# Preparation in 18 slots per image, rims separate from expansion, large loads in 4096-byte pieces

### What does this kernel compute?

```python
# x: (16, 512, 64, 64) f32; K = 7
# layer 0: the image makes its own depthwise 7x7 filter
g = groupnorm(x)                                              # 32 groups
key = softmax(einsum('bchw,oc->bohw', g, K_w) + K_b, over pixels)   # 49 maps ("logits")
filters = einsum('bcn,bnk->bck', g, key)                      # 49 taps per channel ("gather")
filters = conv0_w @ filters + conv0_b                         # 512 x 512
filters = relu(layernorm(filters over channels and taps) * ln_w + ln_b)
filters = conv1_w @ filters + conv1_b
x = x + depthwise_conv(g, filters, pad=3)
# layer 1: spectral product on the first and last 64 channels, others only add 0
g = groupnorm(x)
X = fft2(g); Y[:, :64] = X[:, :64] * weights1; Y[:, -64:] = X[:, -64:] * weights2
x = x + real(ifft2(Y))
```

### What does the change do?

An image has 18 slots in place of 16, and its filter is ready after 30 slots in place of 26 (25 for the last image). Layer norm and `conv1` of an image stand 3 or 2 slots later, behind the next image's logits; `fil_stats` stands behind `next_stats1` and the next image's statistics. Of the 64 convolution steps 21 are then in preparation, 13 in forward, 30 in mix; the steps of the last image's block are numbers 24 to 27, as before, which now stand at forward places 3 to 6 in place of 0 to 3. `rims` runs up to 4 steps ahead of the step done and no longer waits for `expand`. The copies have their own slots (`COPY_AT`), where the image is loaded and its rims are known. The loads of `xt` (images and spectral weights) are cut into 4096-byte pieces.

```diff
+PIECE = 4096
-PERIOD, SPAN = 16, 26
+PERIOD, SPAN, LAST_SOONER = 18, 30, 5
 START = [PERIOD * _b for _b in range(IMGS)]
 READY = [_s + SPAN for _s in START]
-CONV_AT = (1, 11, 12, 13, 14, 15)
-LAST_CONV_AT = (16, 18, 20, 21, 23, 24, 25)
-SHIFT_FROM = START[-1] + 11
+READY[-1] -= LAST_SOONER
+RIMMED = [_s + 6 for _s in START]
+CONV_AT = (1, 13, 14, 15, 16, 17)
+COPY_AT = (2, 3, 4, 13, 14, 15)
+LAST_CONV_AT = (13, 14, 17, 18, 20, 21, 22, 23, 24)
+SHIFT_FROM = START[-1] + 13
...
-         11: ["gather3", "total"], 12: ["taps"], 13: ["conv0"], 17: ["ln_mean"], 19: ["ln_var"], 22: ["conv1"],
-         25: ["bias_fold"]}
+         11: ["gather3", "total"], 12: ["taps"], 13: ["conv0"], 20: ["ln_mean"], 21: ["ln_var"], 24: ["conv1"],
+         28: ["bias_fold"]}
...
-          10: ["turn3", "weigh"], 11: ["total", "next_stats0"], 13: ["next_stats1"], 15: ["fil_stats"],
-          18: ["ln_mean"], 19: ["ln_var"], 20: ["ln_relu"], 26: ["bias_out"]}
+          10: ["turn3", "weigh"], 11: ["total"], 12: ["next_stats0"], 14: ["next_stats1"],
+          20: ["fil_stats", "ln_mean"], 22: ["ln_var"], 23: ["ln_relu"], 28: ["bias_out"]}
...
-        eng.dma_start(self.weights[kx % WRING], self.wts[kx]).then_inc(self.w_in[kx % WRING], 16)
+        eng.dma_start(self.weights[kx % WRING], self.wts[kx], max_dma_last_dim=PIECE).then_inc(self.w_in[kx % WRING], 16)
...
-            eng.dma_start(xt[:, slot], x_pix[b, slot - first]).then_inc(x_in[slot], 16)
+            eng.dma_start(xt[:, slot], x_pix[b, slot - first], max_dma_last_dim=PIECE).then_inc(x_in[slot], 16)
...
+        def pieces_at(s, table, pieces):
+            found = []
+            for b in reversed(range(IMGS)):
+                at = s - START[b]
+                if b == IMGS - 1 and at >= 15:
+                    at += LAST_SOONER
+                found += [(pieces[name], b) for name in table.get(at, ())]
+            return found
+        def known_steps(s, since):
+            return next((i for i, k in enumerate(ORDER) if since[STEPS[k][0]] > s), NSTEP) - 1
...
-            def ahead(n):
-                conv.rims(pool, n)
-                conv.expand(pool, n)
...
+                conv.upto("rim", min(done + XR, known_steps(s, RIMMED)), lambda m: conv.rims(pool, m))
+                conv.upto("expand", min(done + EXPAND_AHEAD, known_steps(s, READY)), lambda m: conv.expand(pool, m))
...
+                if n is not None:
+                    conv.upto("copy", n, both_copies)
+                    conv.evacuate(act, n)
+                    done = n
+                if s >= SHIFT_FROM:
+                    conv.upto("copy", min(done + COPY_AHEAD, known_steps(s, RIMMED)), both_copies)
+                elif s % PERIOD in COPY_AT:
+                    conv.upto("copy", min(done + XR, conv.next["copy"], known_steps(s, RIMMED)), both_copies)
```

More of the change, by code:

```diff
@@ L98, in order_steps @@
     for s in range(READY[-1] + 1):
-        free = s - START[-1] in LAST_CONV_AT if s >= START[-1] + PERIOD else s % PERIOD in CONV_AT
+        free = s - START[-1] in LAST_CONV_AT if s >= START[-1] + CONV_AT[1] else s % PERIOD in CONV_AT
         if len(order) % GSTEPS == 0:
@@ L115 @@
 BLOCK_DONE = [1 + max(ORDER.index(FIRST[_b] + _i) for _i in range(BLOCK_STEPS)) for _b in range(IMGS)]
-ACT_SHIFTS = 2 + sum(n is not None for n in SLOT_STEP[:SHIFT_FROM])
-PE_AT = {0: ["mean"], 1: ["var"], 2: ["logits0"], 3: ["logits1"], 4: ["logits2"], 5: ["logits3", "rims", "logit_bias"],
+ACT_SHIFTS = sum(n is not None for n in SLOT_STEP[:SHIFT_FROM])
+PE_AT = {0: ["mean"], 1: ["var"], 2: ["logits0"], 3: ["logits1"], 4: ["logits2"], 5: ["logits3", "logit_bias", "rims"],
          7: ["peer_max", "eturn0", "eturn1"], 8: ["gather0", "eturn2"], 9: ["gather1", "eturn3"], 10: ["gather2"],
-         11: ["gather3", "total"], 12: ["taps"], 13: ["conv0"], 17: ["ln_mean"], 19: ["ln_var"], 22: ["conv1"],
-         25: ["bias_fold"]}
@@ L125 @@
-DVE_AT = {0: ["stats2", "sum_means", "group_mean"], 1: ["group_var"], 2: ["means_by_tile"], 3: ["early_stats"],
-          5: ["logit_bias", "rims"], 6: ["logit_max"], 7: ["turn0", "peer_max"], 8: ["turn1"], 9: ["turn2"],
-          10: ["turn3", "weigh"], 11: ["total", "next_stats0"], 13: ["next_stats1"], 15: ["fil_stats"],
-          18: ["ln_mean"], 19: ["ln_var"], 20: ["ln_relu"], 26: ["bias_out"]}
-ACT_AT = {1: ["root"], 6: ["exp"], 7: ["eturn0", "eturn1"], 8: ["eturn2", "peer_exp", "image0"], 9: ["eturn3", "image1"],
-          10: ["image2"], 11: ["normalise", "early_image"], 12: ["taps"], 14: ["conv0"], 19: ["ln_root"], 22: ["conv1"]}
@@ L131 @@
-POOL_AT = {23: ["band_fill"]}
-SP_AT = {2: ["spectral0", "spectral1"], 24: ["band_out"], 25: ["bands_in"], 26: ["spectral2"]}
+         11: ["gather3", "total"], 12: ["taps"], 13: ["conv0"], 20: ["ln_mean"], 21: ["ln_var"], 24: ["conv1"],
+         28: ["bias_fold"]}
+DVE_AT = {0: ["stats2", "sum_means", "group_mean"], 1: ["group_var"], 2: ["means_by_tile"], 3: ["early_stats0"],
+          4: ["early_stats1"], 5: ["logit_max", "rims"], 7: ["turn0", "peer_max"], 8: ["turn1"], 9: ["turn2"],
+          10: ["turn3", "weigh"], 11: ["total"], 12: ["next_stats0"], 14: ["next_stats1"],
+          20: ["fil_stats", "ln_mean"], 22: ["ln_var"], 23: ["ln_relu"], 28: ["bias_out"]}
@@ L133 @@
+ACT_AT = {0: ["root"], 6: ["exp"], 7: ["eturn0", "eturn1"], 8: ["eturn2", "peer_exp", "image0"], 9: ["eturn3", "image1"],
+          10: ["image2"], 11: ["early_image"], 12: ["normalise", "taps"], 14: ["conv0"], 22: ["ln_root"], 24: ["conv1"]}
+POOL_AT = {25: ["band_fill"]}
+SP_AT = {2: ["spectral0", "spectral1"], 26: ["band_out"], 27: ["bands_in"], 29: ["spectral2"]}
 UNITS = HW // P
@@ L544, in _ @@
             conv.upto("load", XR - 1, lambda m: conv.load(sp, m))
-            schedule(step, pieces, SP_AT)
+            for s, n in enumerate(SLOT_STEP):
+                step(n, pieces_at(s, SP_AT, pieces))
         @block.gpsimd
@@ L578, in band_fill @@
                                             turn_mask[:, q // TPAIRS:q // TPAIRS + 1], None, ALU.mult).then_inc(p_bias_sel, 1)
-            def step(n, work):
-                for piece, b in work:
+            done = -1
+            for s, n in enumerate(SLOT_STEP):
+                done = done if n is None else n
+                for piece, b in pieces_at(s, POOL_AT, {"band_fill": band_fill}):
                     piece(b)
-            schedule(step, {"band_fill": band_fill}, POOL_AT, ("expand", EXPAND_AHEAD, ahead))
+                conv.upto("rim", min(done + XR, known_steps(s, RIMMED)), lambda m: conv.rims(pool, m))
+                conv.upto("expand", min(done + EXPAND_AHEAD, known_steps(s, READY)), lambda m: conv.expand(pool, m))
         @block.scalar
@@ L663, in _, with both_copies @@
                 pieces[f"image{m}"] = lambda b, m=m: next_image(b, m)
[L665 to L671, removed]
+            def both_copies(m):
                 conv.copy(act, m)
@@ L678, in _ @@
                 act.dma_start(dst[:], src).then_inc(dense_in, 16)
-            schedule(step, pieces, ACT_AT, ("copy", COPY_AHEAD, ahead))
+            done = -1
+            for s, n in enumerate(SLOT_STEP):
+                for piece, b in pieces_at(s, ACT_AT, pieces):
+                    piece(b)
+                if n is not None:
[6 more added lines that the diff above has]
+                    conv.upto("copy", min(done + XR, conv.next["copy"], known_steps(s, RIMMED)), both_copies)
         @block.vector
@@ L692, in settle, with stats_of @@
                 dve.wait_ge(dve_step, steps[0])
-            def stats_of(b, slot):
+            def stats_of(b, slot, groups=range(CG)):
                 dve.wait_ge(x_in[slot], 16 * x_loads(b, slot))
                 block = x[:, slot].rearrange("p i h c n -> p (i h) c n")
-                for c in range(CG):
+                for c in groups:
                     done(v.bn_stats(stats[:, slot, c].rearrange("p e t -> p (e t)"), block[:, :, c, :]))
@@ L767, in rims @@
                               ).then_inc(conv.rims_set, 1)
[L769 to L772, removed]
             def logit_max(b):
@@ L777, in logit_max @@
                 done(v.tensor_reduce(zmax[:], z_ps[:].rearrange("p a n -> p (a n)"), AX.X, ALU.max))
+                dve.wait_ge(pe_step["rims"], b + 1)
+                done(v.tensor_tensor(zbias[:], kb2[:], zb_ps, ALU.subtract))
                 settle()
@@ L850, in stats_of_next, with early_stats @@
                 if b + 1 < IMGS:
-                    stats_of(b + 1, kept_slot(b + 1) if slot is None else slot)
-            pieces = {f.__name__: f for f in (sum_means, group_mean, group_var, means_by_tile, rims, logit_bias, logit_max,
+                    stats_of(b + 1, slot)
+            def early_stats(b, half):
+                if b + 1 < IMGS:
+                    stats_of(b + 1, kept_slot(b + 1), range(CG // 2 * half, CG // 2 * (half + 1)))
+            pieces = {f.__name__: f for f in (sum_means, group_mean, group_var, means_by_tile, rims, logit_max,
```

(34 more changed lines are left out.)

### Where does the old version spend its time?

The page is one execution under the profiler, slowest core; times in us unless marked ns, Lnnn a source line. Parts: engine busy times, 40 slices in busy tenths (PEclk is TensorE's granted clock), DMA queues, the critical chain, the costliest instruction groups (busy, mean ns, idle before and its releaser), DMA issues. The chain is left out here.

```text
span 948.0 us, 21180 instructions; the slowest of 8 cores (927.1 to 948.0 us)
## 1 busy us (share of the span) xinstructions
PE 582.6 (61%) x9250; PEld 367.3 (39%) x9250; DVE 389.7 (41%) x756; ACT 329.7 (35%) x425; POOL 256.7 (27%) x430
## 2 busy tenths in 40 slices
PE   0178597358975994772283483563656775656645
PEld 0044372234642542350162361542334543434535
DVE  3749857125844270351521713232322321432216
ACT  0101122485237044652273472242423531433110
POOL 4000001540213024753342543214141322531000
PEclk9998578578786886666597695876777878789879
DMA  8936307741392658526557557978888999899749
GB/s 268 281 85 223 133 1 239 174 132 37 89 281 75 115 159 198 149 85 142 94 161 176 146 166 209 300 263 268 249 279 238 303 309 292 275 291 310 276 95 289
DMA packets 142989, 186.22 MB, mean 196 GB/s; under 512 B 106608, under 2 KB 124784, under 8 KB 133552
## 3 DMA queue, kind: packets, MB, share of 16 engines
q1 hardware_dynamic: 133536, 85.16, 35.2%
q10 hardware_dynamic: 9360, 99.70, 31.8%
HBM read 152.32 MB, written 32.51 MB: 195 GB/s over the span
## 5 line engine op out<-in xcount | busy, mean ns | idle before, releaser
L327 PE MATMUL conv_ps<-xs,ws 128*32 128x256 f32 x2048 | 172.5, 490 | 73.7 <-issue 18.7
L284 ACT COPY xs<-xs 32x2512 f32<-32x2512 f32 x64 | 146.5, 2289 | 122.0 <-POOL xs L260 114.1
L303 DVE COPY xs<-xs 64x2504 f32<-64x2504 f32 x50 | 82.0, 1641 | 247.4 <-ACT xs L284 247.3
L327 PEld LDWEIGHTS conv_ps<-xs,ws 128*32 128x32 f32 x2048 | 74.4, 135 | 156.0 <-issue 94.6
L275 POOL TENSOR_TENSOR ws<-bands,ch_mask 128x256 f32<-128x256 f32 x128 | 90.3, 722 | 95.4 <-DMA bands<-band 95.4
L1453 PE MATMUL m_ps<-xt,xr 128*32 128x64 f32 x4224 | 83.1, 241 | 43.2 <-issue 40.9
L1453 PEld LDWEIGHTS m_ps<-xt,xr 128*32 128x32 f32 x4224 | 76.7, 125 | 55.0 <-issue 52.8
L252 POOL COPY xs<-rim 32x144 f32<-32x144 f32 x64 | 22.8, 356 | 261.8 <-DMA xs<-in_x_steps 261.8
L699 DVE BATCH_NORM_STATS2 stats<-xt 128x6 f32<-128x256 f32 x256 | 84.9, 410 | 20.7 <-DMA xt<-in_x_pix 20.7
L787 DVE STREAM_TRANSPOSE xt<-xt 128x1024 f32<-128x1024 f32 x64 | 73.0, 1206 | 0.0
L295 ACT ACTIVATE stage<-conv_ps,cbias 128x256 f32<-128x256 f32 x128 | 53.9, 474 | 38.4 <-PE conv_ps L327 37.5
(11 more groups left out here) (132 smaller groups left out, 668.9 us busy)
## 6 DMA issues: line engine op xcount, KB each, us to landing
xt<-in_wts ACTq DMA_DIRECT2D x31, 2048.0 KB, 11.4
xt<-in_x_pix ACTq DMA_DIRECT2D x11, 2048.0 KB, 13.3
xs<-in_x_steps SPq DMA_DIRECT2D x64, 315.0 KB, 5.5
y_rest<-stage SPq DMA_DIRECT2D x48, 256.0 KB, 5.5
xt<-in_x_pix SPq DMA_DIRECT2D x5, 2048.0 KB, 20.0
bands<-band SPq DMA_DIRECT2D x128, 64.0 KB, 4.3
spec<-xh SPq DMA_DIRECT2D x2, 2112.0 KB, 8.8
y_blk<-stage SPq DMA_DIRECT2D x16, 256.0 KB, 3.5
```

The source lines that it names most:

```text
L284: self.nc.scalar.copy(self.xs[QP:2 * QP, n % XR, :, 0:ERUN - 1], self.xs[0:QP, n % XR, :, 1:ERUN]).then_inc(self.copied, 1)
L303: self.nc.vector.tensor_copy(self.xs[2 * QP:4 * QP, n % XR, :, 0:ERUN - 2], self.xs[0:2 * QP, n % XR, :, 2:ERUN]).then_inc(self.shifted, 1)
L327: ins = self.nc.tensor.matmul(self.ps[n % 2][QP * q:QP * (q + 1), part], lhs, rhs, start=s == 0, stop=s == 1)
```

### What were the times without the change?

| what | before |
|---|---|
| median of 3 runs | 945.27 us |
| profiled execution, own time | 949.84 us |
| its span, slowest core | 948.0 us (cores 927.1 to 948.0) |
| TensorE busy | 582.6 us (61%) |
| VectorE busy | 389.7 us (41%) |
| ScalarE busy | 329.7 us (35%) |
| GpSimd busy | 256.7 us (27%) |
| moved by DMA | 186.22 MB, 196 GB/s over the span |

### Faster or slower?

Run time went up by 2.3%.

The changed kernel took 966.08 us (median of 4 runs, 963.78 to 974.59) against 947.93 us for the kernel before (median of 4): ratio 1.0231, 95% interval 1.0122 to 1.034. It is slower; whether by more than 2% the interval leaves open.

The account below looks back on a forecast made before the run. Preparation was taken to be bound by waits (GpSimd for filter bands, ScalarE's copies behind rims), not by one full engine. Saving 42 us there, less 10 in mix and 5 in forward, nets 27 us: 917 us, range 890 to 941.

Parts of the forecast that it names:

- Preparation shortens by about 42 us: Preparation: two periods save 26 us and the last image's tail 16 us, about 42 us together.
- Three steps of a period go at 3 us in place of 5.5, and the first copy's late start goes: 13 us in each of two periods: Preparation: rims and copies worked ahead save 7.5 us, the first copy's start some 5 us, per period; 26 us in two.
- The tail has three steps fewer, 16 us: Last image's tail in preparation: three steps fewer, at 5.5 us each, save 16 us.
- Smaller pieces should let the bands through sooner: Preparation: smaller load pieces let filter bands through image loads sooner; no separate size given.
- Three more steps cost mix 10 us: Mix: three more steps at 2.3 us each cost 7 us, perhaps 10 with the bands' small packets.
- the late block costs forward 5 us: Forward: the last image's block, done only right before its statistics, exposes its store and reload, about 5 us.
- The rival named ahead: Preparation saves only three moved steps, 16 us; TensorE's order and image loads bind it; pieces slow mix's weights; about 943 us.

### Why was the prediction wrong?

The prediction was 917 us (890 to 941), a gain of 27 us (from 945.27 us that gives 918): 42 us saved in preparation, 15 us given back in forward and mix. Measured were 966.08 us, ratio 1.0231.

**The main cause, overlooked.** The change moves VectorE's layer-norm relu behind the next image's logit max and, for the last image, behind the shifted copy of a convolution step. The prediction did not price this; it treated the new slots of layer norm as free. With the relu alone put back, the changed kernel took 941.74 us, ratio 0.9972 (0.9946 to 0.9997), where it had 1.0231. With the relu alone moved late, the old kernel took 967.3 us, ratio 1.0229 (1.018 to 1.0279). So the relu explains the whole loss, and about half of the 49 us between forecast and measurement. The other half is that the rest of the change gained 0.3% in place of the 3% forecast; the points below tell why.

Two costs make up the relu's. In three images the 128 x 128 products of `conv1`, the last product of an image's filter, started only behind logit max and relu, and TensorE's next work for the new image stood behind them: 9.5 us from the softmax's exponent to that work in place of 3.9 to 5.4, 14.8 us together. In the last image VectorE waited 14.14 us in a copy with the relu behind it; moving the relu ahead shortened the tail, here from TensorE's next work after the exponent to the band store, by 9.5 us. VectorE has one program, so a chain of eight short operations waits for whatever is ahead of it. The Trainium skill (Perfetto Trace Analysis, "Tensor Engine Instruction (MATMUL, LD_WEIGHTS)") says that ScalarE, VectorE and GpSimd are strict FIFO. The trace agrees: the reciprocal starts at 402.25, right behind the copy that ends at 402.22, though the root that it reads had been written at 387.39.

**"Preparation shortens by about 42 us."** It shortened by 5.3 us, from 420.3 to 415.0 in the mean of the cores, and by 34.6 us once the relu was put back. So the total was near for the rest of the change, but not for the reasons given. Of the 34.6 us the tail of the last image gave 19.5 (89.9 to 70.4, from its exponent to its band store), the period from image 1's exponent to image 2's 8.9 (106.2 to 97.3), that from image 2's to image 3's 1.6 (88.1 to 86.5), and all ahead of image 1's exponent 4.6.

**"Three steps of a period go at 3 us in place of 5.5, and the first copy's late start goes: 13 us in each of two periods."** A period is an image's run of slots; a step is one of the 64 of the convolution. Measured with the relu put back: 8.9 and 1.6 us. In the changed kernel itself TensorE took from the end of the gather to the next image's first statistics product 36.4 us between images 2 and 3, and 36.6 before; between images 1 and 2 it fell by 6.9 us (53.5 to 46.6). ScalarE's wait for rims did fall, from 71.7 to 21.5 us, but it became a wait of GpSimd for the image piece of a later step (131.7 us in place of 60.9). The step that failed is that rims and copies of four steps could be worked ahead. The image pieces have four buffers; in the period shown two of them still held steps whose products TensorE reaches only behind the gather and `conv0`, so two steps were copied ahead. The rims of the next one waited 31.72 us for its piece, and the expansion of an earlier step stood behind those rims. The filter bands, whose issue takes 25.46 us under the image loads, stand ahead of that piece in the DMA queue, but on seven of eight cores they were out 0.5 to 6.6 us before its buffer came free, and on the eighth 0.9 us after. So issuing the piece ahead of the bands would not have removed this wait (in the last image's tail, where the bands were out 2.0 to 4.3 us after the buffer came free, it could have shortened it by that). Expanding ahead of such rims, or more buffers, was not tried.

**"The tail has three steps fewer, 16 us."** Near in size, but hidden by the relu: the tail, from the last image's exponent to its band store, was 4.8 us shorter in the changed kernel (89.9 to 85.1), 19.5 with the relu put back. Three steps put back into the tail's new slots cost more than that, 23.8 us with the late relu and 23.0 without: their products stand ahead of the variance and of `conv1` in TensorE's program, and rims ahead of the bands in GpSimd's.

**"Smaller pieces should let the bands through sooner."** No. With whole 16384-byte rows GpSimd waited 63.5 us for bands, with pieces 66.6 us, and the ratio of 1.0132 (1.0028 to 1.0237) overlaps that of the changed kernel.

**"Three more steps cost mix 10 us; the late block costs forward 5 us."** Mix was near: 11.9 us (331.3 to 343.2). With 24 steps in preparation mix was 327.7 us, 15.5 us less for three steps, 5.2 us each against the 2.3 to 3.3 forecast. Forward was under-sized (no row stood behind the 5 us): 11.9 us more from the last band store to mix, where VectorE waits 15.79 us for the reloaded block. With the block done first again this stretch fell by 6.5 us only, from 165.0 to 158.5, so the late block is not the whole of it; what the rest is stays open.

**The rival named ahead** (only the moved steps help, 16 us, and the pieces slow mix: 943 us) was wrong too. With the relu put back 941.74 us came near its time by luck: preparation was 34.6 us shorter and not 16, and no run shows the pieces slowing mix, which took 349.2 us in whole rows and 343.2 us in pieces.

**The clock.** The profiled execution of the changed kernel had a lower granted clock, 0.766 in the mean of the cores against 0.784. It explains part of the difference between the traces: with the relu put back the clock was 0.794, and preparation was some 5 us shorter beyond the two costs named. Part of the relu's cost itself runs through it: behind the late relu all 32 `conv1` (four images, eight cores) took 7.03 to 7.04 us at 0.50, with the relu put back 4.99 us in the mean. A lower clock all along is not the main cause: in the old kernel the late relu cost its 2.3% at a mean clock of 0.772 against 0.776, and the gaps and the tail changed as told at the same instructions on every core. Whether the later relu lowers the clock beyond `conv1` stays open.

### What carries over to other kernels?

When work is moved behind another image's stage, list for each in-order engine what then stands ahead of it, and who waits for its result: here eight operations of together 2.3 us, moved by a slot or two, cost 2.3% because TensorE's next work stood behind their consumer. Running one operation ahead of another in one program also moves its waits ahead: rims before expansion turned a wait for bands into a wait for an image piece, which had to wait for a free buffer. With four buffers, two of them still held, work could run two steps ahead and not four. A change with several parts that nearly cancel is best read as a sum of stages at fixed marks, and each part tried in both kernels.

### What was not expected of the hardware?

The same 32 matrix products of `conv1` took 3.77 us on one core with the relu first and 7.04 us in the changed kernel. The windows of the two, with the granted clock third from the end (busy us of TensorE, its weight loads, VectorE, ScalarE and GpSimd ahead of it), first the changed kernel's core 0:

```profile
246.90:253.70 6.80, 6.80 (x32) 6.80 (x33) 4.37 (x4) 0.00 (x0) 0.00 (x0) 0.50 0.01 2
```

then core 0 with the relu first:

```profile
228.90:232.50 3.60, 3.60 (x33) 3.60 (x33) 3.43 (x7) 2.06 (x2) 0.00 (x0) 1.00 0.03 5
```

0.50 is the lower of the two levels, 1.2 GHz, and 1.00 the upper, 2.4 GHz. In the first the engine had stood idle for 3.28 us just before, in the second it had not. On the other seven cores with the relu first the same `conv1` took 6.35 to 6.81 us, and in the kernel before image 2's `conv1` took 7.06 us at 0.50 on seven of eight cores, with no idle time ahead of it on any. So the idle time is not the only thing that sets the level.

Eight DMAs of 64 KB took 25.46 us to issue, although a median issue of such a DMA takes 0.64 us and lands 4.3 us after its start: while three 2 MB loads of another engine ran, it was the issue that waited, and with it all that stands behind in the same queue. With the loads in whole rows, in the kernel before, it was 24.70 us.
